# Two graph layers and a dense tail in one kernel: edge comparisons moved one step, the carried sums' two parts in one product, comparison matrices loaded instead of computed

## The chip, the cores and the metric

The kernel runs on one core of a Trainium2 chip. The metric is the device time of one execution in microseconds (us). An execution of the kernel before takes 3588.14 us (median of three runs, 3587.36 to 3588.81 us).

## The reference

50,000 nodes with 256 features each, and 12,500 edges (`src`, `dst`) whose list is sorted by `dst`. Three graph layers are computed, with layer norms between them:

```
gat(h, W, heads):      # self loops added to the edges
    h = h @ W;  e = leaky_relu(a_src[src] + a_dst[dst])
    alpha = softmax of e over the edges with the same dst
    out = segment_sum(h[src] * alpha, dst) + bias

x1 = layernorm(x + gat(elu(gat(layernorm(x), W1, 8 heads of 64)), W2, 1 head of 256))
msg = relu(x1[src] + edge_attr);  z = x1 + segment_sum(msg, dst)
h = relu(z @ W1 + b1) @ W2 + b2
out = layernorm(x1 + layernorm(x1 + relu(h)))
```

Most nodes have no edge at all. Every node goes through a dense part that treats it as if it had none, and the rows of the nodes with an edge are then computed again and written over it.

## The kernel before

`build` (L134) runs these phases one after the other, with a barrier of all engines between them: `prepare` (tables, weights), `dense` (all nodes, 98 groups of 512), `gat1_softmax`, `gat1_messages`, `gat2_scores`, `gat2_softmax`, `gat2_messages` and `gine`. The last six are for rows with an edge. The edges lie in T = 98 tiles of P = 128.

**How a segment sum is made.** Because the edges are sorted by destination, the sum over the edges with the same destination, for each of a tile's 128 edges, is one matrix product: a 128x128 matrix of comparisons "edge i has the same destination as edge j" times the tile's messages. A segment can have begun in an earlier tile. A second comparison matrix says which edges have the same destination as the last edge of the tile before. It is multiplied with the sums of the tile before, and only row 127 of those sums matters: `prev_col` (L335-338) is -1 everywhere but in partition 127, where it holds that last destination. `same_and_carry` (L693) makes both matrices with two VectorE comparisons (L697, L698) of `dst_row` (the tile's 128 destinations in every partition, broadcast by a transfer) with `dst_col` and `prev_col`.

**Phases as staged loops.** Each engine has its own program. `each_item` (L109) takes pairs (lag, stage): in step c the engine runs each stage for item c - lag, in the order of the pairs. Engines meet only at semaphores. The order of the pairs and the lags are thus the order of the work of each engine, written out by hand. The middle of the loop is a hardware loop of `PER` steps.

**`gat1_messages` (L701)**, 98 items of one tile, PER = 4. It multiplies the gathered rows of both edge ends with W1 in two parts (each 32-bit number is split into a high part, which ScalarE makes by a copy to the fp32r type, and the low rest, which GpSimd or VectorE makes by a subtraction), sums the messages, adds the node's own share, applies elu, transposes and multiplies with W2.
- TensorE (order at L839): `hidden_src` of item c (6 products of 512 columns, L784-786), `turn` of c-4 (4 transposes, L822), `hidden_dst` of c (6 products, L784-786; it waits for `own` of c-1, L953), `sum_up` of c-1 (L802, L803: the same-matrix times the high and low parts of the messages), `sum_before` of c-1 (L812, L813: the carry-matrix times the high and the low parts of the sums before), `second` of c-5 (13 products of 258 columns, L831-835).
- VectorE (order at L983): `segments` of c (the two comparisons, L697, L698; it waits for the transfers of item c), `own` of c-2 (L953), `lo_of_sums` of c-3 (L959), `elu` of c-4 (L972), `whole` of c-3 (L965), `messages` of c-1 (L945), `lo_of_elu` of c-5 (L980).
- ScalarE: `hi_of_sums` (L861), `copy_fix` (L886), `hi_of_rows` (L847; it waits for the transfers of item c), `hi_of_elu`, `exp_of`, `hi_of_messages`. GpSimd: `lo_of_rows` (L902), `lo_of_messages` (L910), and a scatter (L915).
- SyncE issues the transfers: per step the loads of `ht` (L752) and `dst_row` (L755) for item c, the store of item c-7's result (L760, which waits for `copy_fix`), and the store of both comparison matrices of item c-1 into `ends_dram` (L766). The last one is what `gine` reads later.

**`gat2_messages` (L1685)**, 49 items of two tiles, PER = 3. A load (L1719-1721) brings `x_own` and `fix` (256 KB each) and the broadcast `dst_row` (128 KB); it waits until `make_y` of the item three before is done. ScalarE scales the messages (L1775), copies the sums (L1782) and writes the normalized rows (L1792). VectorE's order (L1851): `segments` of c (four comparisons), `variance` of c-2 (L1839), `own` of c (L1815), `make_y` of c-1 (L1825), `shift_of` of c-2 (L1848), `y_sums` of c-1 (L1834). GpSimd computes a power (L1730) and scatters the two tiles (L1736).

**`gine` (L1855)** already reads both matrices from `ends_dram` (L1901) in place of comparing.

## Time and profile before

| what | value |
| --- | --- |
| median of 3 runs | 3588.14 us (3587.36 to 3588.81) |
| the profiled execution's own time | 3594.37 us |
| its span in the profile | 3592.6 us |
| busy share of the span: TensorE / VectorE / ScalarE / GpSimd | 85% / 80% / 62% / 67% |
| mean granted TensorE clock | 0.945 of full speed |
| `gat1_messages`, first to last L831 product | 2285.95 to 2841.53 us |
| `gat2_messages`, first to last L697 comparison | 3026.6 to 3210.1 us |

The shares are means over phases with different limits, so the text below reads single phases. The profile writes names without their digits: `gat_messages_...` stands for buffers of both `gat1_messages` and `gat2_messages`, which the line numbers tell apart; `bank` is a PSUM bank. In rows of the timeline the columns are the start in us, the duration in us, the engine (SPq is the queue of SyncE's transfers; for it the duration is that of the issue), the line, the operation, output <- inputs, shape, count, and in brackets the idle time of the engine before it and what ended it. TensorE's products overlap in the pipeline, so the distance of their starts is what one costs.

### The profile page before, as it was taken

To read this page: it belongs to the slowest core of one execution; us is meant where nothing else is said; L and a number is where in the kernel's file an instruction comes from. 1 tells how busy PE (TensorE), PEld (TensorE's weight loads), DVE (VectorE), ACT (ScalarE), POOL (GpSimd) and SP (SyncE) were. 2 spreads that over 40 slices of the span, in tenths; PEclk is the share of its full clock that TensorE was granted. 3 is DMA by queue.
4 is the path that set the end of the run, shared out by engine and by line. 5 is a ranking of instruction groups with operands and counts; after the bars stand their busy time and mean duration, and the time that the engine had idled before them with its cause. 6 is when DMAs were issued, how large, how long until landed. Compare 5 with 4: busy or idle time off the path is not lost. (4 is left out here: it accounts for less than half of the span.)

```text
span 3592.6 us, 68072 instructions
## 1 busy us (share of the span) xinstructions
PE 3063.7 (85%) x18831; PEld 2630.0 (73%) x18831; DVE 2875.1 (80%) x5977; ACT 2233.9 (62%) x4514; POOL 2399.8 (67%) x2430
## 2 busy tenths in 40 slices
PE   0799999999999999999999991899999602658986
PEld 0688888888888888888888881788888501327775
DVE  3588888888888888888888886787888555867887
ACT  0677777777777777777777761455555301654554
POOL 0577777777777777777777760566666573767886
PEclk8899999999999999999999995899999855989999
DMA  2333433433333343343343330334433233754443
GB/s 51 112 127 125 146 134 124 139 137 128 135 137 131 132 140 131 128 144 131 124 146 134 124 113 34 96 115 121 119 118 119 91 99 90 226 183 149 147 150 99
DMA packets 285721, 451.76 MB, mean 126 GB/s; under 512 B 34582, under 2 KB 200617, under 8 KB 285430
## 3 DMA queue, kind: packets, MB, share of 16 engines
q1 hardware_dynamic: 252698, 368.38, 31.4%
q0 software_dynamic: 32928, 82.38, 7.0%
q8 instruction: 27, 0.44, 0.1%
q14 instruction: 68, 0.56, 0.1%
HBM read 198.58 MB, written 259.62 MB: 128 GB/s over the span
## 5 line engine op out<-in xcount | busy, mean ns | idle before, releaser
L1384 POOL TENSOR_TENSOR dense_elu_lo<-dense_elu,dense_elu_hi 128x512 fp32r<-128x512 f32 x392 | 519.9, 1335 | 256.7 <-ACT dense_elu_hi L1317 256.6
L1203 PE MATMUL bank<-w_part,dense_elu_lo 128*128 128x256 f32 x1568 | 441.7, 282 | 0.0
L1202 PE MATMUL bank<-w_part,dense_elu_hi 128*128 128x256 f32 x1568 | 441.3, 281 | 0.0
L1201 PE MATMUL bank<-w_part,dense_elu_hi 128*128 128x256 f32 x1568 | 441.2, 281 | 0.0
L1374 POOL TENSOR_TENSOR dense_ve_rstd_shift<-dense_ve_rstd_shift,minus_half 128x4 f32<-128x4 f32 x392 | 399.9, 1020 | 32.6
L1166 PE MATMUL bank<-dense_xt_hi,w1n_part 128*128 128x512 f32 x784 | 319.7, 408 | 5.1 <-DVE dense_xt_lo L1458 4.7
L1167 PE MATMUL bank<-dense_xt_lo,w1n_part 128*128 128x512 f32 x784 | 310.7, 396 | 0.0
L1168 PE MATMUL bank<-dense_xt_hi,w1n_part 128*128 128x512 f32 x784 | 310.2, 396 | 0.0
L1317 ACT ACTIVATE dense_elu_hi<-dense_elu 128x512 fp32r<-128x512 f32 x392 | 246.8, 630 | 94.8 <-DVE dense_elu L1478 94.8
L1202 PEld LDWEIGHTS bank<-w_part,dense_elu_hi 128*128 128x128 f32 x1568 | 295.9, 189 | 8.7
L1203 PEld LDWEIGHTS bank<-w_part,dense_elu_lo 128*128 128x128 f32 x1568 | 297.2, 190 | 0.0
L1201 PEld LDWEIGHTS bank<-w_part,dense_elu_hi 128*128 128x128 f32 x1568 | 296.8, 189 | 0.0
L1478 DVE SCALAR_TENSOR_TENSOR dense_elu<-dense_elu,bank 128x512 f32<-128x512 f32 x392 | 265.1, 676 | 31.2 <-ACT dense_elu L1306 19.2
L1306 ACT ACTIVATE dense_elu<-bank,minus_one 128x512 f32<-128x512 f32 x392 | 254.7, 674 | 9.6 <-PE bank L1168 9.6
L1422 DVE BATCH_NORM_STATS2 dense_sums<-dense_v 128x6 f32<-128x512 f32 x392 | 258.2, 701 | 0.3
L1458 DVE TENSOR_TENSOR dense_xt_lo<-bank,dense_xt_hi 128x512 fp32r<-128x512 f32 x196 | 133.9, 683 | 128.3 <-ACT dense_xt_hi L1270 128.3
L1201 PE MATMUL bank<-mw_part,dense_hid_hi 128*128 128x256 f32 x784 | 221.7, 283 | 0.0
L1203 PE MATMUL bank<-mw_part,dense_hid_lo 128*128 128x256 f32 x784 | 221.6, 283 | 0.0
L1202 PE MATMUL bank<-mw_part,dense_hid_hi 128*128 128x256 f32 x784 | 220.4, 281 | 0.0
L1393 POOL TENSOR_TENSOR dense_x1b<-dense_y,beta 128x1024 f32<-128x1024 f32 x98 | 215.2, 2196 | 0.0
L910 POOL TENSOR_TENSOR gat_messages_msg_lo<-gat_messages_msg,gat_messages_msg_hi 128x512 fp32r<-128x512 f32 x98 | 130.4, 1330 | 125.2 <-ACT gat_messages_msg_hi L855 125.2
L1287 ACT ACTIVATE dense_v<-dense_v,dense_ve_rstd_shift 128x256 f32<-128x256 f32 x392 | 202.9, 596 | 12.7 <-DVE dense_ve_rstd_shift L1429 12.7
(326 smaller groups left out, 10306.0 us busy)
## 6 DMA issues: line engine op xcount, KB each, us to landing
dense_x<-in_x SPq DMA_DIRECT2D x97, 512.0 KB
h_dram<-dense_h SPq DMA_DIRECT2D x97, 512.0 KB, 3.8
x_dram<-dense_y SPq DMA_DIRECT2D x97, 512.0 KB, 3.3
out<-dense_v SPq DMA_DIRECT2D x97, 512.0 KB, 3.1
ht_dram<-dense_ends_t SPq DMA_DIRECT2D x98, 256.0 KB, 2.1
gat_messages_ht<-ht_dram SPq DMA_DIRECT2D x98, 256.0 KB
x_own_dram<-dense_edge_ends SPq DMA_DIRECT2D x98, 128.0 KB, 2.8
ends_dram<-gat_messages_ends SPq DMA_DIRECT2D x98, 128.0 KB, 1.7
```

Of the source, the lines that this page charges most:

```text
L1166: pe.matmul(to, w[0][:, c, ch], chunk(hi[:, c, :, :]), start=(c == 0), stop=False)
L1167: pe.matmul(to, w[0][:, c, ch], chunk(lo[:, c, :, :]), start=False, stop=False)
L1168: last = pe.matmul(to, w[1][:, c, ch], chunk(hi[:, c, :, :]), start=False, stop=(c == KC - 1))
L1201: pe.matmul(part, hi[:, m, 2 * q + r, :], w[0][:, m, 0:D], start=False, stop=False)
L1202: pe.matmul(part, hi[:, m, 2 * q + r, :], w[1][:, m, 0:D], start=False, stop=False)
L1203: last = pe.matmul(part, lo[:, m, 2 * q + r, :], w[0][:, m, 0:D], start=False, stop=(r == 1 and m == chunks - 1))
L1306: act.activation(elu[item.slot(2)][:, m, :, 0:p], bank_cols(h_bank[m % 2], p), ACT.Exp, bias=k.minus_one[:, 0:1])\
L1317: act.activation(elu_hi[item.slot(2)][:, m, :, 0:p], elu[item.slot(2)][:, m, :, 0:p], ACT.Copy)\
L1374: pool.tensor_tensor(rstd[n][s][0:p, :], ve[n][s][0:p, :], k.half[0:p, :], ALU.pow)\
L1384: pool.tensor_tensor(elu_lo[s][:, m, :, 0:p], elu[s][:, m, :, 0:p], elu_hi[s][:, m, :, 0:p].bitcast(F32), ALU.subtract)\
L1422: last = dve.bn_stats(sums[n][s][0:p, q, :], two(t, q, p).rearrange("p r d -> p d r"))
L1478: dve.scalar_tensor_tensor(e, e, 1.0, bank_cols(h_bank[m % 2], p), ALU.min, ALU.max)\
```

## The change

1. `prepare` writes the last destination of the tile before into partition 95 of `prev_col` as well (a second small transfer; the wait counts to 32). The carry-matrix then has two rows that aren't zero, 95 and 127.
2. `gat1_messages`: one tile `sums` in place of `sums_hi` and `sums_lo`. The high part is copied only for partitions 96 to 127 and to there; the low part is computed from the same 32 partitions and written into partitions 64 to 95. One product (carry-matrix times `sums`) then adds both. All four buffers are set to zero at the start (four memsets in place of two).
3. `gat1_messages`, VectorE: `segments` gets the lag 1 and runs between `whole` and `messages`, where it had lag 0 and ran first. The store of the matrices gets the lag 2.
4. `gat2_messages`: the matrices are loaded from `ends_dram` (256 KB an item) in place of the broadcast `dst_row` (128 KB); VectorE's four comparisons an item are gone, `own` now waits for the load, and `variance` comes first. TensorE waits for the load in place of the comparisons.
5. `gat2_messages` and `gine`: the sums' copy (L1782, L2019) covers 32 partitions in place of 128, and one more buffer is set to zero.

```diff
+                sp.dma_start(k.prev_col[P - 33:P - 32, 1:T], k.dst_dram[0:T - 1, P - 1:P].rearrange("t a -> a t"))\
+                    .then_inc(prev_in[0], 16)
+                sp.wait_ge(prev_in[0], 32)
...
-        msg_hi, msg_lo, sums_hi, sums_lo = (ring(n, [P, HC], F32R) for n in ("msg_hi", "msg_lo", "sums_hi", "sums_lo"))
+        msg_hi, msg_lo, sums = (ring(n, [P, HC], F32R) for n in ("msg_hi", "msg_lo", "sums"))
+        hi_rows, lo_rows = slice(P - 32, P), slice(P - 64, P - 32)
...
-            each_item(sp, T, PER, (0, load), (7, store), (1, store_ends))
+            each_item(sp, T, PER, (0, load), (7, store), (2, store_ends))
...
-                pe.matmul(to, ends[s][:, 1, :], sums_hi[(s + PER - 1) % PER][:, :], start=False, stop=False)
-                pe.matmul(to, ends[s][:, 1, :], sums_lo[(s + PER - 1) % PER][:, :], start=False, stop=True)\
+                pe.matmul(to, ends[s][:, 1, :], sums[(s + PER - 1) % PER][:, :], start=False, stop=True)\
                     .then_inc(sum_ps.at(item), 1)
...
-                act.activation(sums_hi[s][:, :], sum_bank[item.slot(2)][:, :], ACT.Copy)\
+                act.activation(sums[s][hi_rows, :], sum_bank[item.slot(2)][hi_rows, :], ACT.Copy)\
                     .then_inc(sum_hi_set.at(item), 1)
...
-                dve.tensor_tensor(sums_lo[s][:, :], sum_bank[item.slot(2)][:, :], sums_hi[s][:, :].bitcast(F32), ALU.subtract)\
+                dve.tensor_tensor(sums[s][lo_rows, :], sum_bank[item.slot(2)][hi_rows, :],
+                                  sums[s][hi_rows, :].bitcast(F32), ALU.subtract)\
                     .then_inc(sum_lo_set.at(item), 1)
...
-            each_item(dve, T, PER, (0, segments), (2, own), (3, lo_of_sums), (4, elu), (3, whole), (1, messages), (5, lo_of_elu))
+            each_item(dve, T, PER, (2, own), (3, lo_of_sums), (4, elu), (3, whole), (1, segments), (1, messages), (5, lo_of_elu))
...
-                nodes = k.dst_dram[two, :].rearrange("(a t) e -> a (t e)", a=1).broadcast_to([P, 2 * P])
+                ends_rows = k.ends_dram[two, :, :].rearrange("t p n -> p t n")
...
-                sp.dma_start(dst_row[s][:, :, :].rearrange("p t e -> p (t e)"), nodes).then_inc(rows_in.at(item), 16)
+                sp.dma_start(ends[s][:, :, :, :].rearrange("p t n e -> p t (n e)"), ends_rows).then_inc(rows_in.at(item), 16)
...
-                pe.wait_ge(same_set.at(item), same_set.count(item))
+                pe.wait_ge(rows_in.at(pair(item)), rows_in.count(pair(item), 48))
...
-                    act.activation(sums[t.slot(2)][:, :], sum_bank[t.slot(3)][:, 0:D], ACT.Copy)\
+                    act.activation(sums[t.slot(2)][P - 32:P, :], sum_bank[t.slot(3)][P - 32:P, 0:D], ACT.Copy)\
...
-            each_item(dve, T // 2, PER, (0, segments), (2, variance), (0, own), (1, make_y(0)), (1, make_y(1)), (2, shift_of),
+            each_item(dve, T // 2, PER, (2, variance), (0, own), (1, make_y(0)), (1, make_y(1)), (2, shift_of),
                       (1, y_sums))
```

The order of the instructions on VectorE inside the loop of `gat1_messages`, one step, before (ISA and REGISTER_ALU rows are waits and address arithmetic of the loop):

```order
L697 ISA
L697 TENSOR_SCALAR gat_messages_ends<-gat_messages_dst_row,dst_col 128x128
L698 REGISTER_ALU
L698 TENSOR_SCALAR gat_messages_ends<-gat_messages_dst_row,prev_col 128x128
L953 REGISTER_ALU
L953 TENSOR_TENSOR gat_messages_y<-bank,ps 128x512
L959 TENSOR_TENSOR gat_messages_sums_lo<-bank,gat_messages_sums_hi 128x512
L972 SCALAR_TENSOR_TENSOR gat_messages_y<-gat_messages_expd,gat_messages_y 128x512
L965 TENSOR_TENSOR gat_messages_y<-bank,gat_messages_y 128x512
L945 ISA
L945 TENSOR_TENSOR gat_messages_msg<-bank,p 128x512
L979 REGISTER_ALU
```

The same place in the change (its lines lie two to five further down), from `own` on:

```order
L957 TENSOR_TENSOR gat_messages_y<-bank,ps 128x512
L963 TENSOR_TENSOR gat_messages_sums<-bank,gat_messages_sums 32x512
L977 SCALAR_TENSOR_TENSOR gat_messages_y<-gat_messages_expd,gat_messages_y 128x512
L970 TENSOR_TENSOR gat_messages_y<-bank,gat_messages_y 128x512
L699 ISA
L699 TENSOR_SCALAR gat_messages_ends<-gat_messages_dst_row,dst_col 128x128
L700 REGISTER_ALU
L700 TENSOR_SCALAR gat_messages_ends<-gat_messages_dst_row,prev_col 128x128
L946 REGISTER_ALU
L949 ISA
L949 TENSOR_TENSOR gat_messages_msg<-bank,p 128x512
```

The comparisons, with their wait for a transfer, stood ahead of `own` (L953) and now stand behind `whole` (L970), for an item one step older. The low part of the sums (L959, now L963) covers 32 partitions.

VectorE inside the loop of `gat2_messages`, the head of one step before:

```order
L697 ISA
L697 TENSOR_SCALAR gat_messages_same<-gat_messages_dst_row,dst_col 128x128
L698 REGISTER_ALU
L698 TENSOR_SCALAR gat_messages_carry<-gat_messages_dst_row,prev_col 128x128
L1807 REGISTER_ALU
L697 ISA
L697 TENSOR_SCALAR gat_messages_same<-gat_messages_dst_row,dst_col 128x128
L698 REGISTER_ALU
L698 TENSOR_SCALAR gat_messages_carry<-gat_messages_dst_row,prev_col 128x128
L1838 ISA
L1839 TENSOR_SCALAR gat_messages_ve<-gat_messages_stats 128x2
L1815 REGISTER_ALU
```

and in the change, from the same point:

```order
L1844 TENSOR_SCALAR gat_messages_ve<-gat_messages_stats 128x2
L1817 ISA
L1820 ISA
L1820 SCALAR_TENSOR_TENSOR gat_messages_x_own<-gat_messages_fix,ps,gat_messages_x_own 128x256
L1820 ISA
L1820 SCALAR_TENSOR_TENSOR gat_messages_x_own<-gat_messages_fix,ps,gat_messages_x_own 128x256
```

Four comparisons are gone, and the small `variance` (L1839, now L1844) stands ahead of the instruction that waits for the load.

## Rows read from the trace of the kernel before

**Rows 1.** Busy time of each engine in a stretch (the windows' view).
```profile
core 0: us, PE busy (x) PEld busy (x) DVE busy (x) ACT busy (x) POOL busy (x), PEclk, DMA share, GB/s
2300.00:2550.00 250.00, 245.60 (x1405) 211.50 (x1404) 203.16 (x341) 139.81 (x298) 160.82 (x128) 1.00 0.40 117
```
**Rows 2.** Timeline of TensorE: the product that opens `second`, once an item.
```profile
2285.95 0.28 PE L831 MATMUL bank<-fix_bias,ones 128*128 128x258 f32 x1
...
2380.04 0.29 PE L831 MATMUL bank<-fix_bias,ones 128*128 128x258 f32 x1
...
2385.74 0.29 PE L831 MATMUL bank<-fix_bias,ones 128*128 128x258 f32 x1
...
2828.90 0.29 PE L831 MATMUL bank<-fix_bias,ones 128*128 128x258 f32 x1
```
**Rows 3.** The same timeline, first of the four summing products of one item.
```profile
2379.11 0.40 PE L802 MATMUL bank<-gat_messages_msg_hi,gat_messages_ends 128*128 128x512 f32 x1
```
**Rows 4.** Timeline of one late step: load, comparison, TensorE's wait.
```profile
2407.93 0.35 SPq L755 DMA_DIRECT2D gat_messages_dst_row<-dst_dram  x1
...
2411.58 0.29 DVE L697 TENSOR_SCALAR gat_messages_ends<-gat_messages_dst_row,dst_col 128x128 fp32r<-128x128 f32 x1 [2.68 <-DMA gat_messages_dst_row<-dst_dram]
...
2412.86 0.48 PE L784 MATMUL bank<-w1n_part,gat_messages_ht_hi 128*128 128x512 f32 x1 [0.60 <-DVE gat_messages_y L953]
```
**Rows 5.** Waits between 2300 and 2800 us: total us, times, longest.
```profile
DVE gat_messages_ends L697 <- DMA gat_messages_dst_row<-dst_dram: 88.8, 45, 2.7
...
PE bank L784 <- DVE gat_messages_y L953: 10.7, 22, 0.9
...
ACT gat_messages_ht_hi L847 <- DMA gat_messages_dst_row<-dst_dram: 0.9, 3, 0.3
```
**Rows 6.** Single lines: duration in ns, min/median/max, first and last start.
```profile
L697 DVE TENSOR_SCALAR gat_messages_ends<-gat_messages_dst_row,dst_col x98: 269/286/1385, 2259.1 to 2818.6; 128x128 fp32r<-128x128 f32 x98
L972 DVE SCALAR_TENSOR_TENSOR gat_messages_y<-gat_messages_expd,gat_messages_y x98: 672/684/2493, 2274.4 to 2835.6; 128x512 f32<-128x512 f32 x98
L902 POOL TENSOR_TENSOR gat_messages_ht_lo<-gat_messages_ht,gat_messages_ht_hi x98: 1265/1312/1836, 2259.8 to 2821.8; 128x512 fp32r<-128x512 f32 x98
```
**Rows 7.** Timeline of VectorE at the start of `gat1_messages`.
```profile
2255.46 0.48 DVE L928 MEMSET gat_messages_sums_hi<- 128x512 f32 x1 [1.07 <-PEq L223]
...
2259.07 0.29 DVE L697 TENSOR_SCALAR gat_messages_ends<-gat_messages_dst_row,dst_col 128x128 fp32r<-128x128 f32 x1 [2.58 <-DMA gat_messages_dst_row<-dst_dram]
```
**Rows 8.** The first comparison of a tile in `gat2_messages`.
```profile
L697 DVE TENSOR_SCALAR gat_messages_same<-gat_messages_dst_row,dst_col x98: 268/286/551, 3026.6 to 3210.1; 128x128 f32<-128x128 f32 x98
```
**Rows 9.** Timeline of `gat2_messages`, one turn of its loop.
```profile
3123.88 0.37 SPq L1719 DMA_DIRECT2D gat_messages_x_own<-x_own_dram  x1
...
3124.95 0.36 SPq L1721 DMA_DIRECT2D gat_messages_dst_row<-dst_dram  x1
...
3129.01 0.29 DVE L697 TENSOR_SCALAR gat_messages_same<-gat_messages_dst_row,dst_col 128x128 f32<-128x128 f32 x1 [0.56 <-DMA gat_messages_dst_row<-dst_dram]
...
3129.93 0.87 DVE L1815 SCALAR_TENSOR_TENSOR gat_messages_x_own<-gat_messages_fix,ps,gat_messages_x_own 128x256 f32<-128x256 f32 x2
...
3130.72 0.74 DVE L1825 TENSOR_TENSOR edge_rows<-bank,gat_messages_x_own 128x256 f32 x2
```
**Rows 10.** Windows in `gat2_messages`, columns as in rows 1.
```profile
3120.00:3140.00 20.00, 12.63 (x42) 6.14 (x40) 16.61 (x56) 13.20 (x32) 14.93 (x16) 1.00 0.74 237
...
3122.00:3123.00 1.00, 0.99 (x5) 0.59 (x4) 1.00 (x5) 0.44 (x2) 0.65 (x1) 1.00 1.05 383
3124.00:3125.00 1.00, 0.19 (x1) 0.00 (x0) 0.57 (x1) 1.00 (x3) 0.70 (x2) 1.00 0.19 58
```
**Rows 11.** Timeline of ScalarE as `gat2_messages` drains, with all loads landed.
```profile
3212.26 1.09 ACT L1792 ACTIVATE edge_rows<-edge_rows,gat_messages_shift,gat_messages_rstd 128x256 f32<-128x256 f32 x2 [0.68 <-DVE gat_messages_shift L1848]
...
3215.54 1.09 ACT L1792 ACTIVATE edge_rows<-edge_rows,gat_messages_shift,gat_messages_rstd 128x256 f32<-128x256 f32 x2 [0.75 <-DVE gat_messages_shift L1848]
```
**Rows 12.** Timeline of SyncE's transfers in `prepare`.
```profile
48.43 0.79 SPq L336 DMA_DIRECT2D prev_col<-dst_dram  x1
...
57.36 0.60 SPq L341 DMA_DIRECT2D prepare_w1n<-prepare_z_bias  x1
```

More of the change, by code:

```diff
@@ L926, in _ @@
         def _(dve):
-            for t in (sums_hi, sums_lo):
-                last = dve.memset(t[PER - 1][:, :].bitcast(F32), 0.0)
+            for t in sums:
+                last = dve.memset(t[:, :].bitcast(F32), 0.0)
             last.then_inc(zero_set[0], 1)
@@ L1700, in ring @@
             return [sb(f"{name}{s}", shape, dt) for s in range(slots)]
-        x_own, fix, dst_row = (ring(n, PER, [P, 2, w]) for n, w in (("x_own", D), ("fix", D), ("dst_row", P)))
-        same, carry = (ring(n, TPER, [P, P]) for n in ("same", "carry"))
+        x_own, fix = (ring(n, PER, [P, 2, D]) for n in ("x_own", "fix"))
+        ends = ring("ends", PER, [P, 2, 2, P])
         msg = ring("msg", 3, [P, D])
@@ L1761, in sum_before @@
                     pe.wait_ge(sum_set.at(item - 1), sum_set.count(item - 1))
[L1762 removed]
+                pe.matmul(sum_bank[item.slot(3)][:, 0:D], ends_of(item)[:, 1, :],
                           sums[(item.slot(2) + 1) % 2][:, :], start=False, stop=True)\
@@ L1798, in _, with own @@
         def _(dve):
+            dve.memset(sums[0][:, :], 0.0)
             dve.memset(sums[1][:, :], 0.0).then_inc(zero_set[0], 1)
-            def segments(item):
+            def own(item):
                 s = item.slot(PER)
                 dve.wait_ge(rows_in.at(item), rows_in.count(item, 48))
-                for j in range(2):
-                    t = tile(item, j)
-                    if t.follows(TPER):
-                        dve.wait_ge(sum_ps.at(t - TPER), sum_ps.count(t - TPER))
-                    same_and_carry(dve, t, k, dst_row[s][:, j, :], same[t.slot(TPER)][:, :], carry[t.slot(TPER)][:, :])\
-                        .then_inc(same_set.at(t), 1)
-            def own(item):
-                s = item.slot(PER)
                 for j in range(2):
@@ L2051, in _ @@
         def _(dve):
+            dve.memset(sums[0][:, :], 0.0)
             dve.memset(sums[1][:, :], 0.0).then_inc(zero_set[0], 1)
```

18 lines of the change are left out of this document (13 added, 5 removed).

## The prediction

> **What bounds the kernel now.** I read the windows of each phase first, then the timeline of the engine that is fullest there, then who it waits for. The change touches two phases that take time, so only these are read.
>
> In `gat1_messages` TensorE is busy 245.6 of 250 us at the full granted clock, VectorE 203.2, GpSimd 160.8 and ScalarE 139.8 [rows 1]. TensorE sets the pace, with small gaps. The reader should see how large they are in the distance of the L831 products, one an item. From the first to the last of rows 2 there are 92 distances in 542.95 us, 5.902 us each. A clean step (2380.04 to 2385.74) takes 5.705 us as a mean of such pairs, 5.70 in this one [rows 2]. So 92 x (5.902 - 5.705) = 18.1 us are gaps; 28 of the 92 distances are over 5.8 us.
>
> What makes them shows in rows 4: the `dst_row` load is issued at 2407.93, VectorE sits idle 2.68 us for it until 2411.58, and `own` (L953), which stands behind the comparisons, comes late, so that TensorE waits 0.60 us for it at 2412.86. Between 2300 and 2800 us the comparisons wait 88.8 us in 45 steps, and in 22 steps TensorE waits for L953, 10.7 us in total [rows 5]. Each such gap also empties TensorE's pipeline, which is why the distances hold more than these 10.7 us. ScalarE waits for the same load (L847), but almost never: 0.9 us [rows 5]. It gets there later than VectorE does.
>
> In `gat2_messages` nobody is full: VectorE 16.6 of 20 us, GpSimd 14.9, the transfer engines 0.74 at 237 GB/s [rows 10]. First to last comparison is 183.5 us [rows 8], less 0.4 us between the two of a pair of tiles: 183.1 / 48 = 3.815 us a pair. Its pace is a loop through the transfers, three buffers deep. A load is issued when `make_y` has freed its buffer (3123.88), lands 5.13 us later (3129.01), then come four comparisons and `variance` (0.92 us, to 3129.93), `own` (to 3130.72) and `make_y` (to 3131.46, after which the next load of that chain is issued) [rows 9]. That is 5.13 + 0.92 + 0.79 + 0.74 + some 0.2 to the issue = 7.78 us for two pairs, 3.89 us each, close to the mean of 3.815 us.
>
> **The change part by part.**
>
> *One product for both parts of the carried sums.* In a clean step four 512-column products start from 2379.11 to 2380.04 [rows 2, 3], so one costs 0.93 / 4 = 0.2325 us. One goes, 92 times, on the engine that sets the pace: -21.4 us. Its two operands are made by the same two instructions as before over as many columns, off TensorE's path, so I count them at their old price; they're covered by ScalarE's idle 44% and VectorE's 19% [rows 1]. Without that cover each 0.1 us a step would cost 9 us.
>
> *Comparisons behind `whole`, one step later.* They now find their load landed a whole step ago, so VectorE no longer waits for a transfer ahead of `own`. TensorE needs `own` only two steps after the comparisons that used to stand in front. The gaps are bounded by none and all of them: 0 to -18.1 us. I take -15, near the full end, because the one wait that rows 4 and 5 show ahead of L953 is gone, and the other reader of the load, ScalarE, has hardly waited. Next in line to be late is exactly that L847: the load is issued after `copy_fix` of the step, landing some 3.65 us after the issue of `dst_row` (2407.93 to 2411.58 [rows 4]), and steps of 5.47 us leave 0.23 us less for it. Its result goes through GpSimd to a product about half a step later, so small delays don't arrive. TensorE needs the comparisons of an item one step after they are now made, and the store of the matrices moves by a step with them (SyncE issues the same four transfers a step), so nobody new waits.
>
> The new clean step is 5.705 - 0.2325 = 5.47 us. VectorE's 203.2/250 of 5.87 us is 4.8 us a step, so it stays under the new pace (88%).
>
> *Loading the matrices in `gat2_messages`.* VectorE loses 0.92 us less `variance` (some 0.1) a pair. In the loop of rows 9 both go, since `variance` now stands ahead of the wait: 7.78 - 0.92 = 6.86 us for two pairs. The load grows by 128 KB. In full flight the transfer engines move 383 GB/s [rows 10], 0.34 us for this; by the mean of 237 at a share of 0.74, that is 320 GB/s at share one, 0.41 us. So (6.86 + 0.4) / 2 = 3.63 us a pair where the same reckoning gave 3.89: -0.26 x 48 = -12 us. But a pair then holds 0.74 x 3.815 + 0.41 = 3.23 us of full transfer time, a share of 0.9, and loads and scatters will delay each other more. I take -8 us. Floor: with no load to wait for and no comparisons the draining loop turns in 3.28 us (3212.26 to 3215.54 [rows 11]), paced by ScalarE, VectorE and GpSimd: (3.28 - 3.815) x 48 = -26 us. Ceiling: now 896 KB move in 3.815 us, 240 GB/s; if that were all the memory side gives, 1024 KB need 4.37 us, +26 us. One-microsecond windows at 383 GB/s beside others at 58 [rows 10] speak for a value nearer the floor than the ceiling.
>
> *Small things, together 0.* The second `prev_col` transfer follows one issued at 48.43 us, and the queue's next waits until 57.36 us for VectorE [rows 12]: some 8 us of cover; without it, its issue of 0.79 us. Two more memsets of 0.48 us fall into the 2.58 us that VectorE waits for its first load [rows 7]. One memset in each later phase does the same. Copies of 32 partitions instead of 128: same columns, priced the same.
>
> **Sum:** -21 - 15 - 8 = -44 us. Against the profiled execution's 3594.37 us that is 3550.4 us. This execution lies 6.2 us over the median of the runs shown (3588.14), so the median of the change should be 3544 us.
>
> **A rule that speaks against it.** The comparisons take 286 ns in the median and up to 1385 ns; `elu` (L972) 684 and up to 2493 [rows 6]. Long ones are those that begin while GpSimd is in one of its subtractions (L902, 1312 ns [rows 6]). The Trainium skill (SBUF — State Buffer, Who interferes with whom) says that a VectorE instruction in a two-port mode, which it says `tensor_scalar` can be, and a GpSimd instruction share a port pair under a lock, so that the second to issue is fully blocked until the first ends. By that rule, the comparisons' new place matters, and the trace agrees that they can be stretched.
>
> **The rivals.**
>
> *Slower: the comparisons collide with GpSimd.* Price: a pair of comparisons starts 0.2 us apart and takes 0.4 us of VectorE's step when free, 1385 + about 1385 ns when both are blocked. VectorE's other six instructions are spaced 0.6 us (0.68 long, overlapping), with `elu` at times 1 us more, some 4.2 us. So a blocked step is 4.2 + 2.8 = 7.0 us, against 5.90 now: (7.0 - 5.9) x 92 = +101 us, 3588 + 101 - 8 = 3681 us. It decides the pace from a mean pair of 5.9 - 4.2 = 1.7 us on. Against it: GpSimd's two subtractions fill 2 x 1.31 of 5.5 us, so a random start meets one less than half the time and waits half of it, which adds 0.3 to 0.6 us a step, not 1.3, and a median of 286 ns says that most meet none.
>
> *Only the product comes back.* The load is late for L847 too, ScalarE's later stages slip as VectorE's did, and the gaps stay; `gat2_messages` is flat. -21 us: 3567 us. For it: the load is issued only when `copy_fix` is done, so a late step delays its own successor. Against it: 0.9 us in rows 5.
>
> *The transfer engines saturate in `gat2_messages`.* -36 + 26 = -10 us: 3578 us at the ceiling; half of it, 3565 us. For it: 1.05 share in single windows [rows 10].
>
> *All of both.* No gaps left (-18) and the loop at its floor (-26): -65 us, 3523 us.
>
> **How the numbers follow.** The forecast case has 0.71, only the product 0.11, saturation 0.10, all of both 0.05, collisions 0.03. A difference of 0.2% (7.2 us) is about what a measurement of this kernel can tell from no change. All cases but the collisions are faster by more, apart from the far end of saturation: faster 0.95, same 0.02, slower 0.03. The range from 3526 to 3571 us holds gaps between none and all removed and `gat2_messages` between about -24 and +10 us; it leaves out collisions, the far end of saturation and the very floor.
>
> **What would show it.** In the changed profile: L831 distances of 5.47 us, with few over 5.6; no wait of VectorE for `dst_row` worth naming; TensorE no longer waiting for `own`; the mean of the comparisons below 0.5 us; in `gat2_messages` about 3.65 us a pair, a transfer share near 0.9, and the wait for the load now ahead of `own`. The forecast is wrong if the distances still show a step over 5.9 us in every four, if comparisons take over 1 us in the mean, or if a pair takes over 3.9 us.

## The result and the profile after

| | before | after |
| --- | --- | --- |
| median of the runs taken together | 3587.36 us (3582.08 to 3593.91, 9 runs) | 3576.56 us (3573.93 to 3578.1, 9 runs) |
| profiled execution's own time | 3594.37 us | 3573.93 us |
| its span | 3592.6 us | 3572.2 us |

The ratio is 0.9968, 95% interval 0.9959 to 0.9977: 11 us faster, where 44 had been forecast, and 3576.6 us lies above the range. The sign was right and the size wrong by a factor of four.

The same window as in [rows 1], busy us of each engine after the window's length:

```profile
core 0: us, PE busy (x) PEld busy (x) DVE busy (x) ACT busy (x) POOL busy (x), PEclk, DMA share, GB/s
2300.00:2550.00 250.00, 245.67 (x1376) 207.26 (x1376) 242.23 (x345) 150.46 (x302) 159.27 (x130) 1.00 0.39 117
```

TensorE does 1376 products where it did 1405 and is as busy as before, so its busy time does not say what a step costs (the ends of its pipelined products are modelled). The one engine whose share jumped is VectorE, from 203.2 to 242.2 us. The distances of the opening product of `second` (L833 now) tell the pace:

```profile
2300.06 0.28 PE L833 MATMUL bank<-fix_bias,ones 128*128 128x258 f32 x1
2305.89 0.28 PE L833 MATMUL bank<-fix_bias,ones 128*128 128x258 f32 x1
2311.69 0.28 PE L833 MATMUL bank<-fix_bias,ones 128*128 128x258 f32 x1
```

From the first (2288.56) to the 93rd (2823.65) they are 5.816 us in the mean and lie between 5.59 and 5.91: the irregular gaps of [rows 2] have gone, and what came is a steady 5.8 us, not 5.47. The groups of VectorE and GpSimd between 2300 and 2800 us (busy us, mean ns of one, idle before) and the waits of the same stretch (total, times, longest) show where:

```profile
L699 DVE TENSOR_SCALAR gat_messages_ends<-gat_messages_dst_row,dst_col 128x128 fp32r<-128x128 f32 x87 | 143.6, 1651 | 0.0
L963 DVE TENSOR_TENSOR gat_messages_sums<-bank,gat_messages_sums 32x512 fp32r<-32x512 f32 x86 | 59.8, 696 | 10.2
L700 DVE TENSOR_SCALAR gat_messages_ends<-gat_messages_dst_row,prev_col 128x128 fp32r<-128x128 f32 x86 | 23.7, 275 | 0.0
...
L919 POOL DMA_INDIRECT h_dram<-gat_messages_fix,last_idx x86 | 95.8, 1113 | 39.0 <-issue 39.0
```
```profile
ACT gat_messages_msg_hi L857 <- DVE gat_messages_msg L949: 140.8, 86, 1.7
POOL gat_messages_msg_lo L914 <- ACT gat_messages_msg_hi L857: 140.4, 86, 1.6
...
ACT gat_messages_ht_hi L849 <- DMA gat_messages_dst_row<-dst_dram: 0.2, 1, 0.2
```

The first comparison takes 1651 ns as a mean, the second 275 ns. No wait of VectorE for `dst_row` is left [rows 5], as forecast. But ScalarE waits in all 86 steps for the messages, and GpSimd for ScalarE. One step in the order of time:

```profile
2502.92 1.65 DVE L699 TENSOR_SCALAR gat_messages_ends<-gat_messages_dst_row,dst_col 128x128 fp32r<-128x128 f32 x1
...
2503.17 1.30 POOL L906 TENSOR_TENSOR gat_messages_ht_lo<-gat_messages_ht,gat_messages_ht_hi 128x512 fp32r<-128x512 f32 x1
2504.49 0.27 DVE L700 TENSOR_SCALAR gat_messages_ends<-gat_messages_dst_row,prev_col 128x128 fp32r<-128x128 f32 x1
2504.68 0.68 DVE L949 TENSOR_TENSOR gat_messages_msg<-bank,p 128x512 f32<-128x512 f32 x1
...
2505.39 0.63 ACT L857 ACTIVATE gat_messages_msg_hi<-gat_messages_msg 128x512 fp32r<-128x512 f32 x1 [1.63 <-DVE gat_messages_msg L949]
2505.88 0.67 DVE L957 TENSOR_TENSOR gat_messages_y<-bank,ps 128x512 f32<-128x512 f32 x1
...
2506.10 1.29 POOL L914 TENSOR_TENSOR gat_messages_msg_lo<-gat_messages_msg,gat_messages_msg_hi 128x512 fp32r<-128x512 f32 x1 [1.63 <-ACT gat_messages_msg_hi L857]
...
2506.68 0.70 DVE L963 TENSOR_TENSOR gat_messages_sums<-bank,gat_messages_sums 32x512 fp32r<-32x512 f32 x1
...
2507.40 0.69 DVE L977 SCALAR_TENSOR_TENSOR gat_messages_y<-gat_messages_expd,gat_messages_y 128x512 f32<-128x512 f32 x1
2507.85 1.11 POOL L919 DMA_INDIRECT h_dram<-gat_messages_fix,last_idx  x1 [0.45 <-issue]
...
2508.73 1.65 DVE L699 TENSOR_SCALAR gat_messages_ends<-gat_messages_dst_row,dst_col 128x128 fp32r<-128x128 f32 x1
...
2508.99 1.30 POOL L906 TENSOR_TENSOR gat_messages_ht_lo<-gat_messages_ht,gat_messages_ht_hi 128x512 fp32r<-128x512 f32 x1
2510.30 0.28 DVE L700 TENSOR_SCALAR gat_messages_ends<-gat_messages_dst_row,prev_col 128x128 fp32r<-128x128 f32 x1
2510.50 0.68 DVE L949 TENSOR_TENSOR gat_messages_msg<-bank,p 128x512 f32<-128x512 f32 x1
```

Read it as a loop. (In what follows an instruction is called held, caught or blocked when it lasts far longer than it does when free.) The comparison starts at 2508.73 while the scatter (L919) is out, and ends 0.09 us after the subtraction behind it (L906) does. Behind it the messages start, then ScalarE's upper part, GpSimd's lower part, the next scatter and the next L906, behind which the next comparison ends. From L949 to L949: 0.71 + 0.71 + 1.29 + 0.46 + 1.11 + 0.03 + 1.31 + 0.20 = 5.82 us, the whole step. Each turn puts the comparison where it is caught again.

In `gat2_messages` the first `own` to the last, before (L1815) and in the change (L1820), and the window of [rows 10] in the change:

```profile
L1815 DVE SCALAR_TENSOR_TENSOR gat_messages_x_own<-gat_messages_fix,ps,gat_messages_x_own x98: 470/477/485, 3027.4 to 3211.0; 128x256 f32<-128x256 f32 x98
L1820 DVE SCALAR_TENSOR_TENSOR gat_messages_x_own<-gat_messages_fix,ps,gat_messages_x_own x98: 470/483/533, 3021.3 to 3192.5; 128x256 f32<-128x256 f32 x98
```
```profile
3120.00:3140.00 20.00, 14.01 (x48) 7.31 (x48) 14.45 (x41) 14.95 (x34) 15.91 (x18) 1.00 0.90 291
```

171.2 us where the same stretch took 183.6 us: -12.4 us, 3.57 us a pair where 3.65 had been forecast, with the transfer engines at 0.90, as forecast.

### The profile page after: what moved, and what is told of

It reads as the page before. It is cut to its first block and busy times, and to the rows that moved or that the text cites. A ratio compares the mean times of both kernels' runs of the same rounds, so it can differ in the third digit from the quotient of the medians.

```text
span 3572.2 us, 67543 instructions
## 1 busy us (share of the span) xinstructions
PE 3049.9 (85%) x18733; PEld 2612.4 (73%) x18733; DVE 2921.3 (82%) x5785; ACT 2273.9 (64%) x4514; POOL 2385.9 (67%) x2430
## 5 line engine op out<-in xcount | busy, mean ns | idle before, releaser
L914 POOL TENSOR_TENSOR gat_messages_msg_lo<-gat_messages_msg,gat_messages_msg_hi 128x512 fp32r<-128x512 f32 x98 | 126.4, 1290 | 165.0 <-ACT gat_messages_msg_hi L857 165.0
```

## The experiments

Each kernel was run beside the kernel before on the same chip; the ratio carries the comparison, since that kernel's median moved between 3583.9 and 3589.4 us. "Step" is the mean of the 92 distances of the product that opens `second`. "Two products" means that the two parts of the carried sums lie in two full-height tiles again; "one SBUF input" is another form of the comparisons, shown below.

| kernel | median us | ratio, 95% interval | step us |
| --- | --- | --- | --- |
| the change | 3576.56 | 0.9968 (0.9959 to 0.9977) | 5.816 |
| second and third layer only | 3575.46 | 0.9970 (0.9959 to 0.9981) | 5.832 |
| two products | 3562.24 | 0.9940 (0.9927 to 0.9954) | 5.707 |
| comparisons behind the messages | 3563.85 | 0.9945 (0.9931 to 0.9958) | 5.713 |
| comparisons first, lag 0 | 3572.65 | 0.9967 (0.9955 to 0.9979) | 5.812 |
| one SBUF input, the change's place | 3543.06 | 0.9882 (0.9867 to 0.9897) | 5.485 |
| one SBUF input, first, lag 0 | 3575.10 | 0.9968 (0.9956 to 0.9980) | 5.786 |
| comparisons first, lag 1 | 3544.97 | 0.9878 (0.9863 to 0.9894) | 5.490 |
| the same, two products | 3562.47 | 0.9937 (0.9923 to 0.9950) | 5.707 |
| no lower product | 3556.77 | 0.9918 (0.9905 to 0.9932) | 5.666 |
| exponentials in PSUM | 3561.42 | 0.9926 (0.9912 to 0.9939) | 5.691 |
| thin load of the carry-matrix | 3574.93 | 0.9959 (0.9945 to 0.9973) | 5.818 |
| one SBUF input and thin load | 3543.89 | 0.9875 (0.9860 to 0.9891) | 5.484 |

**Which half gave the 11 us.** The kernel before, with only point 4 and point 5 of the change.

> The kernel before with only the change's second and third layers: gat2_messages loads the comparison matrices, the copies of carried sums take 32 rows; gat1_messages and prepare as before. Expected: gat2_messages as in the changed kernel (its first own to its last 171.2 us where it was 183.6), so 10 to 14 us less than before, 3570 to 3574 beside a kernel before of 3584; the first layer's step stays 5.90. If the two halves of the change add, its first half is worth the change's 10.8 less this, that is nothing or a loss. Rival: the second layer's gain comes only with a first layer that writes something else or ends at another time: less than 5 us here.

It is 11.8 us faster than before, all that the whole change gives. So the first layer's half is worth nothing within the measurement (0.9968 against 0.9970). This run also profiles the old first layer a second time: 5.832 us a step, where the profile on which the forecast rests had 5.902. The 18.1 us of gaps were 11.7 us here (92 x (5.832 - 5.705)); they vary between executions, and the forecast's profile had a large share of them. The step of 5.90 expected here did not come back for that reason.

**The product put back**, and with it the two tiles over all 128 partitions.

```diff
-                pe.matmul(to, ends[s][:, 1, :], sums[(s + PER - 1) % PER][:, :], start=False, stop=True)
+                pe.matmul(to, ends[s][:, 1, :], sums_hi[(s + PER - 1) % PER][:, :], start=False, stop=False)
+                pe.matmul(to, ends[s][:, 1, :], sums_lo[(s + PER - 1) % PER][:, :], start=False, stop=True)
```

> The change with the carried sums' parts in two full-height tiles and two products again, as before; comparisons stay at the change's new place, the second layer loads the matrices. Loop theory: the loop through GpSimd does not contain the product, so the step stays 5.80 to 5.83 us although TensorE has 0.2325 us more to do, and the first comparison is still 1.6 us in nearly every step; total within 3 us of the change's. Rival 1 (TensorE sets the step after all, the product's removal is what gave the 0.086 us a step): step back to 5.90, total 8 us or more above the change. Rival 2 (VectorE is full: the starts at other partitions cost it 0.4 us a step): with them gone the step falls to TensorE's 5.705, total 10 us less.

```profile
L697 DVE TENSOR_SCALAR gat_messages_ends<-gat_messages_dst_row,dst_col 128x128 fp32r<-128x128 f32 x88 | 158.0, 1795 | 0.0
```

More work, and faster: 14 us by the medians, 10 us by the ratios (0.9940 against 0.9968). The loop theory as written there falls: the step is 5.707, TensorE's own, though the first comparison is blocked as much as ever, 1795 ns as a mean. The second rival gave the right number. So the blocked comparison alone does not make 5.82; something in the change's form of the sums adds to it.

**The comparisons at other places, same form.**

```diff
# behind the messages
-            each_item(dve, T, PER, (2, own), (3, lo_of_sums), (4, elu), (3, whole), (1, segments), (1, messages), (5, lo_of_elu))
+            each_item(dve, T, PER, (2, own), (3, lo_of_sums), (4, elu), (3, whole), (1, messages), (1, segments), (5, lo_of_elu))
# first, lag 0 (store_ends at lag 1)
+            each_item(dve, T, PER, (0, segments), (2, own), (3, lo_of_sums), (4, elu), (3, whole), (1, messages), (5, lo_of_elu))
# first, lag 1
+            each_item(dve, T, PER, (1, segments), (2, own), (3, lo_of_sums), (4, elu), (3, whole), (1, messages), (5, lo_of_elu))
```

> The change with the comparisons one place later, behind the messages' multiplication instead of ahead of it. Loop theory: the messages no longer wait for the blocked comparison, ScalarE and GpSimd get them about 1.3 us earlier, the loop of 5.82 us is cut; the comparisons then run while GpSimd waits for ScalarE's upper part, 0.28 us each. Step 5.4 to 5.6 us, total 20 to 38 us less than the change. Rival (VectorE full in any order, or another collision in the new place): step 5.75 or more, total within 5 us of the change.

> The change with the comparisons back at the head of VectorE's order at lag 0 (the store of ends at lag 1, as before); the one product for the carried sums and the stage of the second layer stay. Start of the distances' products to the next (5.902 us before, 5.816 after). Loop theory (the moved comparisons are caught in every step between the scatter and the subtraction of the rows' parts on GpSimd, and the step is that loop's length): the comparisons meet other work again, the loop is broken, TensorE's work less one product of 0.2325 plus the old gaps of 0.197 sets the step: 5.6 to 5.7 us, waits of VectorE for the nodes' numbers are back; total 10 to 18 us less than the change. Rival (VectorE is simply full, or held between instructions that start at other partitions): the place makes no difference, step 5.8 or above, total equal to the change's or up to 10 us more.

> The change with the comparisons (one step later, as in the change, in their old form) at the head of VectorE's order, between lo_of_elu and own. Tests whether the blocking can be foretold from the timeline: in the change's loop this place comes 0.2 us before GpSimd starts the messages' lower part (1.29 us), so the second comparison should fall into it. Theory: it is blocked for up to 1.3 us in most steps, and all of own, lo_of_sums, elu, whole and messages is queued behind it: GpSimd's end to its next end through them is 0.27 + 0.6 + 0.8 + 0.72 + 0.72 + 0.68 + 0.66 + 0.08 + 1.29 = 5.82, and up to 0.4 more where elu meets the rows' part: step 5.8 to 6.2 us, total from the change's to 35 us above it. Rival (it is the place right behind whole alone that is blocked): the comparisons take 0.28 us, step 5.5 to 5.6, total 20 to 30 us less.

Behind the messages the expectation missed: the step is 5.713. The loop that catches one instruction every time is broken, but in every second step both comparisons (about 1.06 and 1.32 us) and `elu` (1.42 to 1.75 us) are caught, and in the others none; their means are 673, 808 and 1133 ns, and the distances repeat in a cycle of four, near 5.48, 5.80, 5.65 and 5.95 us.

First at lag 0 the old wait is back:

```profile
DVE gat_messages_ends L699 <- DMA gat_messages_dst_row<-dst_dram: 88.3, 43, 2.9
```

The step is 5.812 where 5.6 to 5.7 had been expected, and the total 4 us under the change's where 10 to 18 had been. The number is the rival's, but not its reason, since VectorE is not full here: it waits. This run also says something of the kernel before. With one product the shortest distances are 5.48 us, so TensorE has the 0.23 us less to do, but the mean is still 5.812, beside 5.832 with two products at the same place (second and third layer only). The gaps have grown from 11.7 us to 92 x (5.812 - 5.48) = 30.5 us and swallowed the product. So at the old place the step is set by more than TensorE's work plus a fixed amount of gaps. Whether that is the chain through the load alone or also the starts at other partitions, which this kernel has and the old first layer has not, was not separated.

First at lag 1 is the surprise: 31.6 us less than the change (32 us by the ratios), by moving one entry of the order. The total had been expected at the change's or up to 35 us above. But the blocking itself came as foretold from the timeline:

```profile
L700 DVE TENSOR_SCALAR gat_messages_ends<-gat_messages_dst_row,prev_col x90: 273/1316/1342, 2301.5 to 2787.5; 128x128 fp32r<-128x128 f32 x90
```
```profile
2600.69 0.64 DVE L699 TENSOR_SCALAR gat_messages_ends<-gat_messages_dst_row,dst_col 128x128 fp32r<-128x128 f32 x1
2601.24 1.34 DVE L700 TENSOR_SCALAR gat_messages_ends<-gat_messages_dst_row,prev_col 128x128 fp32r<-128x128 f32 x1
2602.50 0.68 DVE L957 TENSOR_TENSOR gat_messages_y<-bank,ps 128x512 f32<-128x512 f32 x1
```
```profile
2601.20 1.29 POOL L914 TENSOR_TENSOR gat_messages_msg_lo<-gat_messages_msg,gat_messages_msg_hi 128x512 fp32r<-128x512 f32 x1
```

The second comparison takes 1316 ns in the median and ends with GpSimd's L914. Its time is nonetheless nearly free: the step is 5.490, beside 5.485 in the kernel below in which nothing is held. The reason that I read from the waits is that GpSimd's next scatter waits 139.1 us in 88 steps for ScalarE's `copy_fix`, so what the comparison holds up on VectorE is back in time. My sum of 5.82 us for that path took the change's spacings; a blocked step in this trace turns in 5.58 (L914 from 2601.20 to 2606.78), and unblocked ones let it catch up. TensorE sets 5.490.

**Another form at the same place.**

```diff
-    dve.tensor_scalar(same, dst_row, k.dst_col[:, at], None, ALU.is_equal)
-    return dve.tensor_scalar(carry, dst_row, k.prev_col[:, at], None, ALU.is_equal)
+    dve.scalar_tensor_tensor(same, dst_row, k.dst_col[:, at], ones, ALU.is_equal, ALU.mult)
+    return dve.scalar_tensor_tensor(carry, dst_row, k.prev_col[:, at], ones, ALU.is_equal, ALU.mult)
```

`ones` is 128 columns of PSUM bank 6, set to one ahead of the loop.

> The change with the two comparisons at the same place, each written as (row equals column) times ones, the ones lying in a PSUM bank, so that each has one input in SBUF and one in PSUM. Loop theory: an instruction of this form does not wait for GpSimd (own and whole, with one operand in PSUM, keep one duration in the trace of after); the comparison takes 0.28 to 0.45 us in every step instead of 1.56, the loop is cut and the step is 5.4 to 5.6 us, total 20 to 38 us less than the change. Rival (the 1.65 us are the comparison's own, or VectorE's hold after an instruction at other partitions): it stays above 1.2 us and the step at 5.8.

> The product merged and the second layer changed, comparisons in the form with one input in SBUF and one in PSUM, but at the old place (head of the order, lag 0). Tells what the change's place is worth once no comparison can be blocked. Theory (the old place waits for the nodes' numbers, 1.03 us a step in the run with the comparisons first): the waits stay, step 5.65 to 5.85 us, total 3562 to 3575, 20 to 30 us above the run with one input in SBUF at the change's place. Rival (the place is worth nothing, only the blocking cost time): step 5.48, total 3543.

At the change's place, between 2300 and 2800 us:

```profile
L708 DVE SCALAR_TENSOR_TENSOR gat_messages_ends<-gat_messages_dst_row,prev_col,bank 128x128 fp32r<-128x128 f32 x91 | 31.0, 341 | 0.0
L707 DVE SCALAR_TENSOR_TENSOR gat_messages_ends<-gat_messages_dst_row,dst_col,bank 128x128 fp32r<-128x128 f32 x90 | 30.4, 338 | 0.0
```

From 1651 to 338 ns with nothing else in the step changed, the step from 5.816 to 5.485, the whole 33.5 us faster (31 us by the ratios). That shows the blocking and its price together (with the starts at other partitions still in the step). The Trainium skill (SBUF — State Buffer, Who interferes with whom) says that a VectorE instruction with at most one SBUF input, outside the two-port modes, does not contend with GpSimd; the trace agrees, 335 to 342 ns in all 90. At the old place the same form gives 5.786: VectorE waits 70.5 us for the nodes' numbers, and `elu`, which has two SBUF inputs, is caught there instead:

```profile
2501.35 2.41 DVE L988 SCALAR_TENSOR_TENSOR gat_messages_y<-gat_messages_expd,gat_messages_y 128x512 f32<-128x512 f32 x1
```
```profile
2500.88 0.99 POOL L927 DMA_INDIRECT h_dram<-gat_messages_fix,last_idx  x1 [1.50 <-ACT gat_messages_fix L898]
2501.90 1.30 POOL L914 TENSOR_TENSOR gat_messages_ht_lo<-gat_messages_ht,gat_messages_ht_hi 128x512 fp32r<-128x512 f32 x1
```

It begins late in a scatter, as the comparison does in the change, and ends 0.56 us after the subtraction that follows. With the comparisons free, the place is worth 0.9968 against 0.9882, 31 us.

**What makes 5.67 or so into 5.82.** Two kernels keep the blocked comparison and take away one thing beside it: the starts at partitions 64 and 96 (this kernel leaves out the product of the lower part, so TensorE's work stays the change's), and `elu`'s second SBUF input (ScalarE writes the exponentials to PSUM banks 6 and 7, two buffers in place of four).

```diff
# no lower product: sums_hi, sums_lo over 128 partitions
+                pe.matmul(to, ends[s][:, 1, :], sums_hi[(s + PER - 1) % PER][:, :], start=False, stop=True)
# exponentials in PSUM
+        expd = k.psum[6:8]
```

> The change with two full-height tiles for the parts of the carried sums, so that no VectorE instruction of the step starts at another partition, and only the product of the upper part: the lower part is computed and not used (the output leaves out the lower parts of the carried sums). Comparisons at the change's place and in its form, blocked as before. Theory (the change's step is a loop from the messages over lo_of_elu, own, lo_of_sums, elu, the scatter, the rows' lower part and the comparisons, in which the three starts at other partitions take 0.25 us): step 5.50 to 5.65 us, total 15 to 29 us less than the change (3576.6). Rival 1 (the blocked comparison alone sets the step, whatever VectorE does beside it): step 5.82, total as the change's. Rival 2 (TensorE's product alone counts): step 5.70 less 0.23, that is 5.47 exactly, with TensorE busy in all of the window.

> The change with ScalarE writing the exponentials into two unused PSUM banks instead of SBUF, so that elu has one input in SBUF and one in PSUM; comparisons at the change's place and in its form. In the change the scatter ends 0.87 us after elu does, with 0.45 us of issue ahead of it and 1.113 us long, where it is 0.99 us long when no elu lies beside it. Theory (elu's second SBUF input holds the scatter back and so is part of the loop): the scatter is 0.99 us again, its issue gap shorter, the step 5.5 to 5.7 us, total 10 to 28 us less than the change, although the first comparison is still blocked. Rival (elu has no part in it): step 5.82, total within 3 us of the change's.

GpSimd in one step of each, first without the lower product, then with the exponentials in PSUM:

```profile
2501.39 1.29 POOL L912 TENSOR_TENSOR gat_messages_msg_lo<-gat_messages_msg,gat_messages_msg_hi 128x512 fp32r<-128x512 f32 x1 [1.63 <-ACT gat_messages_msg_hi L855]
2502.86 1.23 POOL L917 DMA_INDIRECT h_dram<-gat_messages_fix,last_idx  x1 [0.18 <-issue]
```
```profile
2500.19 1.29 POOL L915 TENSOR_TENSOR gat_messages_msg_lo<-gat_messages_msg,gat_messages_msg_hi 128x512 fp32r<-128x512 f32 x1 [1.63 <-ACT gat_messages_msg_hi L858]
2501.93 0.99 POOL L920 DMA_INDIRECT h_dram<-gat_messages_fix,last_idx  x1 [0.45 <-issue]
```

The end of the messages' lower part to the end of the scatter is 1.41 and 1.44 us, and 1.57 us in the change (2507.39 to 2508.96). That is the difference between steps of 5.67, 5.69 and 5.82 (5.50 to 5.65 and 5.5 to 5.7 had been expected). VectorE in the same step without the lower product:

```profile
2501.17 0.68 DVE L955 TENSOR_TENSOR gat_messages_y<-bank,ps 128x512 f32<-128x512 f32 x1
...
2501.83 0.69 DVE L961 TENSOR_TENSOR gat_messages_sums_lo<-bank,gat_messages_sums_hi 128x512 fp32r<-128x512 f32 x1
2502.44 0.79 DVE L974 SCALAR_TENSOR_TENSOR gat_messages_y<-gat_messages_expd,gat_messages_y 128x512 f32<-128x512 f32 x1
```

In the change `elu` starts as L914 ends, since the distances ahead of it have grown (`own` to `lo_of_sums` 0.80 us, `lo_of_sums` to `elu` 0.72; here 0.66 and 0.61), and it lies full length beside the scatter. Without those starts it begins 0.24 us before the lower part ends; with an operand in PSUM it begins at the same place and does no harm. The issue gap stayed 0.45 there, against the expectation; the scatter alone went from 1.11 to 0.99, which is 0.12 of the 0.125 us by which the step fell. The Trainium skill (VectorE: DVE Perf Modes, Two Vector instructions with no wait between them) has a model by which an instruction whose operand in a memory starts in another group of 32 partitions than the last one there did starts only when all earlier ones have finished. The distances agree: 0.80 and 0.72 us behind instructions of 0.67 and 0.70 us, against 0.61 behind one of 0.69.

That either cure takes out 0.13 to 0.15 us is shown; that `elu` beside the scatter is the link is argued from the timelines. One thing is not clean: with the exponentials in PSUM the distance from `elu` to `whole` falls as well, from 0.72 to 0.61 us. It should not count, because VectorE's time ahead of a held comparison does not: without the lower product the six other instructions take 0.27 us less, and the comparison 0.12 us more (1766 ns for 1651), since it still ends when GpSimd's subtraction does. With the other partitions' starts gone, the held comparison still costs 5.67 - 5.485 = 0.18 us a step, 17 us; with them it costs all of 0.33. By the totals the 0.15 us, 14 us, between the change and the kernel without the lower product are 18 to 20 us, within the intervals.

**The product by itself.** First at lag 1, with the two products and full-height tiles.

> The kernel with the comparisons at the head of the order, one step later (the place at which they were hardly blocked, 3545 us), and the carried sums' parts in two full-height tiles and two products again. Measures the forecast's term for the product by itself, with nothing blocked and TensorE busy throughout. Theory: step 5.70 in place of 5.48, 92 times 0.2325, total 3562 to 3568. Rival (TensorE's time is not what sets the step there either, for example since VectorE loses its starts at other partitions at the same time): total 3545 to 3555.

5.707 against 5.490, 0.217 us for 0.2325, and 0.9937 against 0.9878, 21 us: the forecast's term, once nothing else sets the pace.

**The second layer's load.**

```diff
-                sp.dma_start(ends[s][:, :, :, :].rearrange("p t n e -> p t (n e)"), ends_rows).then_inc(rows_in.at(item), 16)
+                sp.dma_start(ends[s][:, :, 0, :], same_rows).then_inc(rows_in.at(item), 16)
+                sp.dma_start(ends[s][P - 32:P, :, 1, :], carry_rows).then_inc(rows_in.at(item), 16)
```

> The change, with gat2_messages loading of the second comparison matrix only its last 32 rows (the others hold no one in any tile, and are set to zero once): the load of 256 KB a pair becomes one of 128 KB and one of 32 KB. First layer as in the change, 5.82 us a step. Theory (the DMA engines, busy 0.83 of gat2_messages, set its pair of 3.57 us since VectorE, ScalarE and GpSimd are all at 0.70 to 0.79): 96 KB of about 950 KB a pair less, pair 3.3 to 3.45 us, total 6 to 13 us less than the change. Rival (a chain between the engines sets it, or the number of the transfers' rows rather than their bytes): pair 3.55 or more, total within 2 us.

> Both together: the comparisons with one input in SBUF and one in PSUM at the change's place, and the thin load of the second matrix. The parts lie in different stages and should add: about 3543 less what the thin load gives beside the change (0 to 13 us), 3530 to 3543; first layer's step 5.48.

First `own` to last took 170.4 us in place of 171.2 beside the change, and 168.8 in place of 170.8 beside the kernel with one SBUF input; in the eleven kernels with the same second layer it lies between 170.8 and 173.2. The totals moved by less than the intervals, beside both partners, and both together gave 3543.89 us, just above the 3530 to 3543 expected. Beside the change a pair takes 3.55 us, the rival's value. 96 KB a pair of some 1 MB less bought at most about 2 us, so the bytes alone do not set that phase. Whether the number of transfers or the chain from load to `make_y` does was not separated.

## Why the prediction was wrong, point by point

- **What bounds it now** (TensorE, with gaps behind the wait for `dst_row`): right in what it names, wrong in taking the two as separate terms. With one product at the old place the gaps grow to 30.5 us, and the step falls by only 0.02 us (5.832 to 5.812). The size of the gaps was also one execution's, 18.1 us there, 11.7 us in another profile of the same code (and 27 of the 92 distances are over 5.8 us, not 28). Subtracting the whole of it and the 6.2 us by which that execution lay over the median counted some of it twice; it costs the forecast a few us, no more.
- **One product, -21.4 us:** the price is right (20 to 21 us, measured with nothing else in the way), but it is paid out only where neither the wait for `dst_row` nor a held comparison sets the pace. In the change the held comparison did.
- **Gaps, -15 us:** the wait went as said, and TensorE's irregular gaps with it. With two products at lag 1 the step is the old clean one, 5.707, at both places, and with one product it is 5.490 (first at lag 1) and 5.485 (one SBUF input), for a forecast clean step of 5.47.
- **The failing step** is "VectorE's 203.2/250 of 5.87 us is 4.8 us a step, so it stays under the new pace (88%)", with the collision's price of "0.3 to 0.6 us a step, not 1.3". It took the comparisons' phase against GpSimd as random and the other six instructions' spacing as unchanged. The phase locks: 1.65 us in each of 87 steps, never 0.28. In total 5.816 - 5.485 = 0.33 us a step, 30 us, most of the 33.5 us between the change and the same change with comparisons that are not held.
- **Where the collision's price came from:** "Long ones are those that begin while GpSimd is in one of its subtractions (L902 ...)" is half of what the trace of the kernel before shows. Its longest `elu`, 2493 ns [rows 6], is longer than a free one and a whole subtraction together (684 + 1312 ns). Between 2300 and 2800 us 44 `elu` are held. 21 of them begin in L902 (1.40 to 1.86 us), two in the 0.02 us ahead of it, and the 21 longest (1.97 to 2.49 us) in the last 0.60 us of the scatter before; the seven that begin earlier in a scatter take 0.68 us. Of the twelve comparisons over 1 us nine begin in the other subtraction, L910, and none in L902. One of the long `elu`:

```profile
2470.63 1.00 POOL L915 DMA_INDIRECT h_dram<-gat_messages_fix,last_idx  x1 [1.86 <-ACT gat_messages_fix L886]
2471.05 2.48 DVE L972 SCALAR_TENSOR_TENSOR gat_messages_y<-gat_messages_expd,gat_messages_y 128x512 f32<-128x512 f32 x1
2471.66 1.31 POOL L902 TENSOR_TENSOR gat_messages_ht_lo<-gat_messages_ht,gat_messages_ht_hi 128x512 fp32r<-128x512 f32 x1
```

So the stretch in which a start is caught is longer than the 2 x 1.31 us that the forecast took, by the end of the scatter, and the change's comparison starts just there, 0.23 us before the scatter's end.
- **The collision rival** had the right mechanism and too large a size. Its threshold, a mean pair of 1.7 us, was passed: 1.57 us from first to second comparison and 0.20 to the messages, 1.77, and the other six make 4.05, 5.82 together. It gave +101 us because it had both comparisons blocked. That this rival could hold in part, and eat the gain without turning the sign, was not among the cases.
- **`gat2_messages`, -8 us:** the sign and the loop's reckoning of -12 us came out (-12.4 in the phase, -11.8 in the total of the kernel with this alone), the term of -8 was mis-sized, and rounding it down for "loads and scatters will delay each other more" was wrong.
- **Small things, 0:** the smaller copies were not free beside a held comparison, where their starts cost 0.15 us a step; where TensorE sets the pace they are (5.485 and 5.490 us). "Same columns, priced the same" holds for their durations (696 ns for `lo_of_sums`, 678 to 692 at full height), not for the distances around them.
- **The saturation rival** falls: at 0.90 of the transfer engines the phase gained.
- **The sum:** with comparisons that are not held the ratio is 0.9882, 42 us, near the 44 forecast. Part of that is luck: the first layer's step gives 92 x (5.832 - 5.485) = 32 us where 36 were forecast, the second layer 12 where 8 were.

Two of the kernels are much faster than the change: the change with the comparisons at the head and lag 1 (3544.97 us, 0.9878), and the change with the comparisons' second operand in PSUM (3543.06 us, 0.9882). The intervals don't tell them apart.

## What to carry to other kernels

When an instruction moves on an engine that shares something with another, lay it on the timeline of the other engine at its new place, and then ask what is released when it ends: if that feeds the blocker's next turn, the two lock and the worst case comes every step, and if it doesn't, even 1.3 us of blocking in most steps can cost nothing. The place of the blocking could be foretold so, its price could not: for the comparisons first at lag 1 up to 35 us more were expected, and 32 us less came. A median from a loop whose phase wanders says nothing of one whose phase is fixed. Take the size of irregular gaps from more than one execution.

## What was not expected of the hardware

- A VectorE instruction that begins late in GpSimd's issue of an indirect transfer can be held not only to the end of that issue but through the subtraction behind it: 1651 ns for 275 in the change, 2409 ns for 691 for `elu` in the run with the comparisons first and one SBUF input. GpSimd's 0.03 us between the two let no one in. Without the lower product the comparison starts 0.36 us before the subtraction, more than the 0.28 us that it takes when free, and is held all the same (2503.76 for 1.77 us).
- Not every start in the issue is caught. Of the `elu` that begin in it in the kernel before and in the kernel with the second and third layer only (28 and 34 between 2300 and 2800 us), all 49 with 0.65 us or less of it left are held, until 0.56 us after the subtraction's end, and all 13 with 0.66 us or more left take 0.68 to 0.69 us. With the comparisons first at lag 0, 24 comparisons begin in the issue and none takes over 0.47 us. `whole`, with one operand in PSUM, begins in it in the change and takes 0.69 us as always. What decides for the comparison is not shown.
- Comparisons with `ones` in PSUM cost 338 ns where the unblocked form costs 275 to 286, and none of the 90 is held: 60 ns bought certainty.
- An instruction over 32 partitions takes the time of one over 128 (696 ns) and adds 0.1 to 0.2 us to the distance to each neighbour when it starts at another partition.
